# Stores of the four node phases issued from ScalarE's queue instead of SyncE's

**Trace summary.** One profiled execution on the slowest core, in us unless ns is written; L12 is line 12 of the kernel. 1 busy time (PEld: TensorE's weight loads), 2 busy tenths in 40 slices (PEclk: granted clock), 3 DMA queues, 4 the chain that ended last, 5 costly groups with the idle time before them and its releaser, 6 DMA issues. The chain is left out here.

```text
span 7095.7 us, 123697 instructions
## 1 busy us (share of the span) xinstructions
PE 5513.5 (78%) x28355; PEld 4096.7 (58%) x28378; DVE 4413.5 (62%) x14949; ACT 2730.9 (38%) x5862; POOL 4540.4 (64%) x4885
## 2 busy tenths in 40 slices
PE   8799956669997987999654534347999998999676
PEld 6466656645556974555311123336777776777665
DVE  3466657744445885666555531216888886777688
ACT  6333345534344653444200000003555543444466
POOL 8588756657776885555265668875655555887322
PEclk9799988879998998999877766668999998999899
DMA  8466655536665753444311144443222223555565
GB/s 322 94 121 124 119 166 178 178 89 124 121 125 165 230 187 103 131 131 131 105 26 27 25 104 75 74 63 97 94 91 92 92 82 69 85 86 81 176 224 191
DMA packets 592302, 851.42 MB, mean 120 GB/s; under 512 B 220782, under 2 KB 340382, under 8 KB 587566
## 3 DMA queue, kind: packets, MB, share of 16 engines
q1 hardware_dynamic: 409646, 693.71, 30.7%
q0 software_dynamic: 182400, 154.98, 15.9%
HBM read 469.60 MB, written 377.54 MB: 119 GB/s over the span
## 5 line engine op out<-in xcount | busy, mean ns | idle before, releaser
L1141 POOL DMA_INDIRECT xg<-x,gidx x600 | 615.7, 1026 | 404.8 <-PE pt L1360 209.7
L320 POOL DMA_INDIRECT agg<-summed,cidx x400 | 639.1, 1598 | 235.8 <-issue 130.3
L2015 PE MATMUL pc_a<-msg_a,same_a 128*128 128x168 f32 x1000 | 258.9, 445 | 420.2 <-issue 300.9
L2015 PEld LDWEIGHTS pc_a<-msg_a,same_a 128*128 128x128 f32 x1000 | 246.4, 301 | 432.9 <-issue 377.1
L393 DVE TENSOR_TENSOR pr<-pf,ws 128x512 f32<-128x512 f32 x200 | 138.3, 692 | 571.8 <-PE pf L480 382.7
L1317 ACT ACTIVATE ob<-po 128x416 f32<-128x416 f32 (+1 forms) x400 | 201.6, 505 | 565.5 <-PE po L1389 315.0
L1881 PE MATMUL pm_m<-arow_m,ones_m 128*128 128x512 bf16 x400 | 178.3, 541 | 308.9 <-DVE apart_m L1821 147.9
L1251 DVE TENSOR_TENSOR pr<-pf,ws 128x512 f32<-128x512 f32 (+1 forms) x250 | 172.3, 689 | 364.2 <-ACT ws L1303 222.9
L1152 POOL DMA_INDIRECT agg<-summed,cidx x200 | 324.9, 1625 | 79.4 <-issue 57.3
L1828 DVE TENSOR_REDUCE top_m<-pm_m 128x8 f32<-128x1024 f32 x200 | 244.0, 1222 | 204.9 <-remote 118.5
L1961 POOL DMA_INDIRECT agg<-summed_a,cidx_a x200 | 318.4, 1592 | 73.7 <-issue 59.4
(11 more groups left out here) (339 smaller groups left out, 18107.8 us busy)
## 6 DMA issues: line engine op xcount, KB each, us to landing
ar_n<-agg SPq DMA_DIRECT2D x194, 322.0 KB
agg<-zero SPq DMA_DIRECT2D x50, 768.0 KB
ar_n<-agg SPq DMA_DIRECT2D x97, 384.0 KB
agg<-zero SPq DMA_DIRECT2D x50, 672.0 KB
ar_n<-agg SPq DMA_DIRECT2D x97, 336.0 KB
agg<-zero_h SPq DMA_DIRECT2D x25, 1288.0 KB, 5.4
agg<-zero SPq DMA_DIRECT2D x50, 644.0 KB
x<-xn_n SPq DMA_DIRECT2D x97, 324.0 KB, 2.8
```

The source lines that it names most:

```text
L320: pool.indirect_dma_start(agg, bass.IndirectOffsetOnAxis(ap=cidx[r][:, t:t + 1], axis=0), summed[u][:, t, :], None, compute_op=ALU.add).th ...
L1141: pool.indirect_dma_start(xg[s][r][:, t, 0:XR], None, x, bass.IndirectOffsetOnAxis(ap=gidx[s][r][:, t:t + 1], axis=0)).then_inc(gathered[r ...
L2015: last = pe.matmul(pc[:, t, 0:W], same[u][:, s, t * P:(t + 1) * P], msg[u][:, s, :], start=(s == t), stop=(s == T - 1))
```

**Old kernel.**

| what | us |
|---|---|
| median of 3 runs (lowest, highest) | 7100.44 (7088.66, 7113.05) |
| the profiled execution's own time | 7097.48 |
| its span in the profile | 7095.7 |
| PE busy over the span | 5513.5 (78%) |
| DVE busy | 4413.5 (62%) |
| POOL busy | 4540.4 (64%) |
| ACT busy | 2730.9 (38%) |
| first and last normalisation, first node phase | 937.5 to 1475.3 |
| second | 2234.7 to 2650.7 |
| third (function `node_phase_2`) | 4878.3 to 5915.1 |
| fourth (function `node_phase_3`) | 6642.8 to 7091.8 |

**Computes.**

```python
x = _layernorm(x + _L0_gnn_ref(x, node_vec1, edge_attr_4, edge_attr_8, ..., src, dst), axis=-1)
x = _layernorm(x + _L1_gnn_ref(x, ...), axis=-1)
x = _layernorm(x + _L2_gnn_ref(x, ...), axis=-1)
x = _layernorm(x + _L3_gnn_ref(x, ...), axis=-1)
return x
# the node part of layer 0, per node:
#   sc = skip product of x, conv = agg @ W2, angle = 0.1 * (ms @ W3) * attr
#   return cos(angle) * sc + sin(angle) * conv
# layer 2 has a second normalisation and two more products; layer 3 gates with silu and sigmoid
```

**Change tried.** In all four node phases the function `store` moves from SyncE's program to ScalarE's. SyncE is left with the loads. In ScalarE's program the store stands first in each step, with lag 4, 6, 7 and 4 in the order of the phases, one more than the lag of `normalise`. The waits at the phase's end for the stores move too. Buffers stay at eight.

```diff
@@ node_phase_01 (node_phase_1 with lags 10 and 6, node_phase_2 with 10 and 7, node_phase_3 with 8 and 4 alike)
-            def store(c, r, k, parts):
-                sp.wait_ge(xn_ok, T * (c + 1))
-                fence(sp)
-                sp.wait_ge(at_ok, c + 1)
-                fence(sp)
-                sp.dma_start(rows_of(xo, c, parts, width), xn[r][0:parts].rearrange("p t c -> p (t c)") if width == XW else xn[r][0:parts, :, 0:width]).then_inc(stored[r], 16)
-
-            node_pipeline(sp, ((0, load), (8, store)))
-            for r in range(RN):
-                sp.wait_ge(stored[r], 16 * ((NC - r) // RN + 1))
+            node_pipeline(sp, ((0, load),))
...
+            def store(c, r, k, parts):
+                a.wait_ge(xn_ok, T * (c + 1))
+                a.wait_ge(at_ok, c + 1)
+                a.dma_start(rows_of(xo, c, parts, width), xn[r][0:parts].rearrange("p t c -> p (t c)") if width == XW else xn[r][0:parts, :, 0:width]).then_inc(stored[r], 16)
+
             if l == 0:
                 a.wait_ge(folded, 4)
-            node_pipeline(a, ((0, copy_turned), (3, normalise)) + (((1, sines),) if l == 0 else ()))
+            node_pipeline(a, ((4, store), (0, copy_turned), (3, normalise)) + (((1, sines),) if l == 0 else ()))
+            for r in range(RN):
+                a.wait_ge(stored[r], 16 * ((NC - r) // RN + 1))
@@ node_phase_1
-            node_pipeline(a, ((0, copy_turned), (5, normalise)))
+            node_pipeline(a, ((6, store), (0, copy_turned), (5, normalise)))
@@ node_phase_3
-            node_pipeline(a, ((0, copy_turned), (3, normalise), (1, gates)))
+            node_pipeline(a, ((4, store), (0, copy_turned), (3, normalise), (1, gates)))
@@ node_phase_2
-            node_pipeline(a, ((3, copy_rows), (6, normalise), (2, column), (2, squares), (3, activate), (1, copy_sums)))
+            node_pipeline(a, ((7, store), (3, copy_rows), (6, normalise), (2, column), (2, squares), (3, activate), (1, copy_sums)))
```

More of the change, by code:

```diff
@@ L895, in normalise, with store @@
                     a.activation(xn[r][:, t, 0:D], y[r % R][:, t, :], ACT.Identity, bias=nr[v][:, n + t:n + t + 1], scale=rs[v][:, 0, n + t:n + t + 1]).then_inc(xn_ok, 1)
-            node_pipeline(a, ((0, copy_turned), (5, normalise)))
+            def store(c, r, k, parts):
+                a.wait_ge(xn_ok, T * (c + 1))
+                a.wait_ge(ln_ok, c + 1)
+                a.dma_start(rows_of(xo, c, parts, XL), xn[r][0:parts].rearrange("p t c -> p (t c)")).then_inc(stored[r], 16)
+            node_pipeline(a, ((6, store), (0, copy_turned), (5, normalise)))
+            for r in range(RN):
+                a.wait_ge(stored[r], 16 * ((NC - r) // RN + 1))
         @block.vector
@@ L2134, in normalise, with store @@
                     a.activation(xn[r][:, t, :], y[u][:, t, :], ACT.Identity, bias=nr[u][:, t:t + 1], scale=rs[u][:, t:t + 1]).then_inc(xn_ok, 1)
-            node_pipeline(a, ((0, copy_turned), (3, normalise), (1, gates)))
+            def store(c, r, k, parts):
+                a.wait_ge(xn_ok, T * (c + 1))
+                a.dma_start(rows_of(out, c, parts, D), xn[r][0:parts].rearrange("p t c -> p (t c)")).then_inc(stored[r], 16)
+            node_pipeline(a, ((4, store), (0, copy_turned), (3, normalise), (1, gates)))
+            for r in range(RN):
+                a.wait_ge(stored[r], 16 * ((NC - r) // RN + 1))
         @block.vector
@@ L2422, in normalise, with store @@
                     a.activation(xn[r][:, t, :], y[u][:, t, :], ACT.Identity, bias=nr[u][:, t:t + 1], scale=rs[u][:, t:t + 1]).then_inc(xn_ok, 1)
-            node_pipeline(a, ((3, copy_rows), (6, normalise), (2, column), (2, squares), (3, activate), (1, copy_sums)))
+            def store(c, r, k, parts):
+                a.wait_ge(xn_ok, T * (c + 1))
+                a.dma_start(rows_of(xo, c, parts, D), xn[r][0:parts].rearrange("p t c -> p (t c)")).then_inc(stored[r], 16)
+            node_pipeline(a, ((7, store), (3, copy_rows), (6, normalise), (2, column), (2, squares), (3, activate), (1, copy_sums)))
+            for r in range(RN):
+                a.wait_ge(stored[r], 16 * ((NC - r) // RN + 1))
         @block.vector
```

**Outcome.** Run time stayed within half a per cent, up by 0.26%.

| | us |
|---|---|
| before, median of 16 runs (lowest, highest) | 7102.02 (7088.43, 7115.33) |
| after, median of 16 runs (lowest, highest) | 7122.38 (7100.62, 7131.08) |
| ratio after to before, 95% interval | 1.0026, 1.0017 to 1.0035 |
| after, span of the profiled execution | 7113.0 (before 7095.7) |

A forecast was written before the change was run, and what follows sets the result against it. It took no node phase to be bound by the stores' old queue: VectorE is busiest in the first (beside a GpSimd-ScalarE latency loop) and fourth, PE in the second and third. Sum: 7100 - 0 + 0 = 7100 us, between 7070 and 7135.

The forecast's parts named there:

- the 0.3% that got the largest chance: Whole kernel: the case of a time within 0.3% of the kernel before, chance 0.65.
- the issue on ScalarE: Head of ScalarE's step, all four phases: added store issue, 0.355 us per chunk, 35 us a phase, taken up by idle time.
- The slower case that was named: Second and first phase: issue delays copies PE needs, or takes longer on ScalarE; 70 us, 7170 us; over 0.3% slower: 0.20.
- the step that gave the loads' new moment 0 us: SyncE's loads: removed wait for the normalised chunk; loads had ten or more microseconds in hand, no engine waiting, so 0 us.
- One premise: SyncE's queue before the change: each load stood behind the store of the chunk eight back, hence behind that chunk's normalisation.

**Why the prediction of no change was wrong.**

The prediction gave 7100 us and no change, with a range of 7070 to 7135. The median of 7122.38 us is inside the range, but the kernel became slower beyond its uncertainty, ratio 1.0026 (1.0017 to 1.0035). That the time lies in the range, and within the 0.3% that got the largest chance, is no merit of the mechanism: a loss of some 20 us was not in the sum and is smaller than the margin.

**Right: the issue on ScalarE costs nothing.** It was expected that 0.36 us per chunk on ScalarE would be taken up by idle time. It took 0.338 us, ScalarE's idle time ahead of the normalisation fell from 164.2 to 111.9 us in the first node phase and from 142.4 to 119.9 in the fourth, and the first, second and fourth node phases kept their lengths within 0.5 us. With the stores of the third phase alone put back on SyncE the total returned to 1.0001 of the kernel before (0.9992 to 1.0011). The slower case that was named, the issue delaying the copies that PE needs in the first and second phase (70 us), did not occur.

**Wrong: the step that gave the loads' new moment 0 us.** The prediction saw that the loads would be issued earlier, asked only whether any engine had waited for them, found none, and wrote 0. The measured term is a loss of 22.0 us in the third phase: an earlier transfer can do harm though it was never late. VectorE's program there is a rolled loop, one pass of which holds eight chunks; its turn is where it begins anew. The old order held each load back until about 0.9 us after a store's issue, and that store until ScalarE had normalised; at one turn that was 5421.24 us, when VectorE had finished its first four additions of the new pass. Freed, the loads follow the sum of the chunk eight back, which GpSimd completes late in a chunk's time, and one of eight goes out just before the turn: at the same turn of the kernel after at 5419.66 us, 1.7 us before VectorE's first instruction of the new pass. One premise was also misread: the store ahead of a load was not that of the chunk eight back but nine back where the lag is 8, and eleven back where it is 10. The zero does not come from that.

**The main cause.** Loads that are issued just before the turn of VectorE's loop lengthen VectorE's wait there, as read from the trace because they delay the DMA packets that bring its instructions. VectorE's wait at the turn grew from 22.3 to 35.7 us over nine turns, and the phase from 1036.8 to 1058.8 us. That the loads at the turn do it was shown from both sides: with the stores back on SyncE and only the loads left at their new moment the phase took 1054.8 us; with the stores left on ScalarE and only the one load of eight that meets the turn made late it took 1039.7 us; and with another of the eight made late instead it took 1060.9 us. That ScalarE's issue, the number of transfers or their total traffic costs the time is excluded by the same three runs: one issues nothing on ScalarE and is slow, two differ only in which load waits.

That the wait is one for instructions is read from the trace, not from an experiment: the profile names no releaser, the wait stands only where the loop begins anew, and it moves with the packets of the instruction queue. Three of them come at each turn; the second starts a median of 2.41 us after the first in the kernel before and 4.09 us in the kernel after, and VectorE's second addition of the pass starts 1.72 to 1.95 us after that second packet at all 63 turns of seven traces. The records do not say to which engine a packet goes. The Trainium skill, "Runtime: NRT & Kernel Launch", "Instruction fetch mechanics", states that a taken branch whose target is outside the current pages forces a DMA fetch before execution goes on, "an ifetch stall"; the trace agrees with it in the 0.8 to 1.0 us and the 1.5 to 1.8 us that VectorE waits at every turn of the third phase before the change, with the DMA engines otherwise empty. That the packets of such a fetch follow one another more slowly when data transfers are on the DMA engines is what the traces of this case show, 4.09 us against 2.41.

**The rest of the 22 us.** From the first to the last normalisation of the third phase VectorE is as busy as before and PE does the same number of instructions, but takes longer for them (before, then after: stretch, length, then PE, weight loads, VectorE, ScalarE and GpSimd, granted clock, DMA share, GB/s):

```profile
4878.30:5915.10 1036.80, 991.74 (x6060) 793.09 (x6058) 881.76 (x3136) 523.71 (x1144) 600.74 (x660) 0.99 0.26 88
4871.50:5930.30 1058.80, 1001.97 (x6060) 803.26 (x6058) 881.72 (x3136) 524.48 (x1145) 600.79 (x660) 0.98 0.25 86
```

On VectorE's side the 22.0 us are all idle time. The waits at issue account for 13.4 of them and the waits for PE's projection right behind the turn for 7.3 (6.8 to 14.1 us). On PE's side 10.2 us are longer busy time and the other 11.8 idle time. PE stands still longer at the turn, 3.63 us against 2.02 in the turn looked at, and afterwards works at a lower clock. The stretches around that turn, before (the first two lines) and after (stretch, length, engines, granted clock, DMA share, GB/s):

```profile
5415.00:5420.00 5.00, 2.51 (x21) 2.14 (x20) 2.48 (x5) 2.58 (x6) 2.21 (x3) 1.00 0.01 3
5420.00:5425.00 5.00, 5.00 (x19) 4.37 (x20) 3.32 (x18) 0.56 (x3) 1.22 (x2) 0.66 0.62 198
```

```profile
5419.00:5424.00 5.00, 2.39 (x20) 2.02 (x18) 1.92 (x3) 2.55 (x6) 2.24 (x3) 1.00 0.59 199
5424.00:5429.00 5.00, 3.52 (x14) 3.52 (x15) 2.99 (x14) 0.27 (x2) 0.96 (x1) 0.66 0.00 2
```

In both kernels the five microseconds behind the turn have a mean granted clock of 0.66, so part of them at the lower of the two levels, 1.2 GHz: a pair of PE's projections takes 0.74 us there and 0.44 at full clock. In the turn looked at the two are alike in this. Over all nine they are not: before, the clock fell behind four turns, for 17.1 us in all, and after the change behind every one, for 44.4 us. PE's 10.2 us of longer busy time for the same instructions go with that. So the longer stop at the turn is, by the trace, paid a second time in slower work of PE behind it; no run changed the clock by itself.

**Why only the third phase.** The other three phases have turns and freed loads too and did not get longer. The DMA view shows what they lack. Below are the queues of the kernel before in the loop of the first phase (1060 to 1440 us, one line), then in that of the third (5100 to 5750 us, two lines):

```profile
q1 hardware_dynamic: 29166, 66.78, 57.6%
```

```profile
q1 hardware_dynamic: 25488, 59.22, 27.4%
q14 instruction: 44, 0.36, 0.2%
```

In the loop of the first phase, and likewise from 2320 to 2620 us in the second and from 6730 to 7060 us in the fourth, no packet of an instruction queue was moved; the kernel after has none there either. So there was nothing of that kind that a load could delay. VectorE's waits at issue at the turns of the fourth phase are 0.4 to 0.5 us each in both kernels (3.7 us over nine), and the first phase has none from 1060 to 1440 us. Why only the third loop fetches was not tried. It is the one with the most work for VectorE: 3136 instructions from the first to the last normalisation, against 1641 to 1896 in the others.

**Left open.** With the loads late and the stores left on ScalarE the phase took 1041.8 us, with the stores put back 1038.7; with the loads early and the stores on SyncE it took 1054.8, in the kernel after 1058.8. The 3 to 4 us in each pair may be the stores, which on ScalarE are issued 3.2 to 3.7 us ahead of VectorE's first addition of a pass. But each is from one profile, two profiles with the same third phase differ by 1.9 us, and the run with a single late load, with the same stores, took 1039.7. The clock is part of it too: over the phase PE was below full clock for 25.2 us with the stores put back, 30.7 with all loads late, 43.9 with the loads alone at the turn and 47.7 in the kernel after.

**What to carry to other kernels.**

Before a wait is taken from a queue of transfers, ask where the freed transfers will land and what else uses the DMA engines there; "nobody waited for this load" says that an earlier load brings nothing, not that it costs nothing. The turn of a rolled loop can be such a place: look for waits put down to issue that recur once per pass of the loop, and for packets of the instruction queue beside them. Where those packets are missing, as in the three other loops of this kernel, earlier loads did no harm. Where they are there, to hold one transfer of a pass back beyond the turn is cheap: here one added wait on one of eight loads brought the phase back from 1058.8 to 1039.7 us.

**What the runs showed of the hardware that was not expected.**

- The turn of the third phase's loop costs VectorE some 2.5 us per pass even with idle DMA engines (22.3 us over nine turns), in two parts, the second of them after one single instruction. The turn of the fourth phase's loop, where no instruction packet is moved, costs it 0.4 us.
- Three 8 KB packets of the instruction queue come per turn of the third phase's loop, about 2.4 us apart, though each is on an engine for only some 0.3 to 0.6 us; with a load in the way the first gap becomes 4.1 us, while no such packet is on an engine for more than 0.83 us.
- PE's stop of 2.0 us at one such turn before, and of 3.6 us at the same turn after, are each followed by five microseconds at a mean granted clock of 0.66. Such a fall came behind four of nine turns before and behind all nine after (17.1 and 44.4 us below full clock).
- The same DMA issue took 0.338 us on ScalarE and 0.355 us on SyncE.
